# An adaLN transformer block on eight cores: the first key heads in float32, the rotary product left in PSUM, weight splits on VectorE

## The chip, the cores and the metric

The kernel runs on all 8 cores of one Trainium2 chip, each core on its own 256 tokens; no core waits for another. The metric is the device time of the slowest core in microseconds. In the profile PE is TensorE's matmul, PEld its weight load, DVE is VectorE, ACT is ScalarE, POOL is GpSimd, SP is SyncE (which here only issues DMAs).

## What is computed

```python
mod = (silu(c) @ wmod).reshape(B, 6, 1, -1)          # sa, ca, ga, sb, cb, gb
ga, gb = sign(g) * maximum(abs(g), 0.25)             # the two gates
h = layernorm(x) * (1 + ca) + sa
x = x + ga * attention(h)     # 32 query heads, 8 key/value heads of 128, rotary
                              # positions, causal window of 128, output projection wo
h = layernorm(x) * (1 + cb) + sb
x = x + gb * (w3 @ (silu(w1 h + b1) * (w2 h + b2)) + b3)
```

x is 2 x 1024 tokens of width 512, everything is float32.

## The kernel before

Each core has three token tiles of 128: one halo tile in front of its two own. All weights come as 46 pieces of 128 x 1024 (`PIECES`), which SyncE loads in order into five staging buffers (`stage`). Products are made by `mm3`: a float32 number is held as an upper part rounded to float32r and a lower part that is the rest, and a product is three matmuls (upper by upper, upper by lower, lower by upper). So each weight piece is split: ScalarE casts it to the upper part (`split`, L591), and then the lower part is the subtraction `stage - upper`, on VectorE (L794) or, for the six pieces in `POOL_SPLITS`, on GpSimd (L1141). The split parts lie in a ring of nine (`wr`). The same is done for h (cast L676, subtraction `h_lo` L896) and for every attention result (`result_hi` L620, `result_lo` L843) and probability tile (`p_hi`, `p_lo`).

**Start.** x is normalised (`xhat`), transposed by TensorE into four PSUM banks and turned into `h32` by ScalarE (L673, one block of 128 channels at a time), as soon as VectorE has made that block's columns of `mod` (L851, L905). The first projection is the first four key heads for all four blocks k (`wk0`, pieces 0 and 1, loaded in four halves): it waits for `h_done` (h_lo) and for `pool_lo`, since here ScalarE casts the half piece (`split_first`) and GpSimd subtracts it (L1136). VectorE also casts the masks `tri` to `swapped` there. SyncE reuses the staging buffers of pieces 0 and 1 for pieces 5 and 6 when GpSimd has split them.

**Jobs.** A job is one projection: ("K", head), ("Q", group, pair of heads) or ("V", tile, part). `FIRST_JOBS` come first: K0 to K3, Q(0,0), Q(0,1), V(1,0), V(0,0), Q(1,0). Then there are 16 slots, one for each unit of attention (`UNITS`: a key head and one of the two tiles); slot u does `SLOT_JOBS[u]`, mostly one Q job and in slots 0, 1, 3, 5, 6, 7, 9, 10, 11 a second job (`EXTRA`). A job's result lies in a PSUM bank (`BANK`); from slot 0 on the jobs take pP1 and pP0 in turn, so that a job reuses the bank of the job before the last (`bank_free`). Q(1,0) takes the bank of K2.

**Rotary.** For K and Q jobs ScalarE copies the bank to `rB` with its halves swapped (`swap`, L606 and L607), GpSimd multiplies that by the sines in place (`sines`, L1115), VectorE multiplies the bank by the cosines into `rA` (`cosines`, L803) and adds both into `kT` or `qT` (`rope_add`, L813). The bank is free when the cosine product is made.

**Order in a slot.** Every engine has its instructions in a fixed order, written out by hand. TensorE: scores(u), transposes of unit u - 1, the slot's jobs, `out_proj` of an earlier unit, P times V of u - 1 (from slot 8 on: of u - 2, after the scores). scores(u) waits until ScalarE has made the exponentials of u - 1 (`u_exp`, L636). VectorE: result_lo, merge and row maximum (which the exponentials need), p_lo, a split, the first job's cosines, reciprocal, a split, the second job's, then the additions of the slot's jobs, further splits, and two `mod_block` for later columns of mod (L851). GpSimd: two masks of probabilities (L1102), the normalisation in some slots, the sines, the splits.

**Tables.** ScalarE's function tables are loaded automatically ahead of the first use of a function that the loaded set lacks: Silu at the start, Exp at the first exponentials, Silu again at `silu(0)` in the feed-forward part.

Of the kernel before, what the change touches and what calls it, by code (L numbers as in the profile page):

```python
# [7 lines left out]
P = 128  # L8
# [48 lines left out]
POOL_SPLITS = [12, 16, 35, 37, 40, 42]  # L57
# [75 lines left out]
def split_count(n):  # L133

    if n in POOL_SPLITS:
        return KT + POOL_SPLITS.index(n) + 1
    return n - 1 - sum(m < n for m in POOL_SPLITS)

# [6 lines left out]
def build(nc, c_in, xs_in, mods_in, wts_in, b12_in, b3_in, tabs_in, hneg_in, out):  # L145
    with ExitStack() as ctx:
# [46 lines left out]
        rs = sb("rs", [P, 2, G], F32)  # L193

# [9 lines left out]
        rA2 = over("rA2", "pr", 0, [P, 2, 512], F32)  # L204
# [31 lines left out]
        wk0_s = [sem(f"pool_loaded{i}") for i in range(KT)]  # L236
        w_in = [sem(f"w_loaded{i}") for i in range(STAGES)]
        wk0_hi, pool_lo = sem("wk0_hi"), sem("pool_lo")
# [35 lines left out]

        def rope_a(r):
            return rA[:, ROPE_BUF[r], :] if ROPE_BUF[r] < 2 else rA2[:, ROPE_BUF[r] - 2, :]
# [38 lines left out]
        def _(pe):  # L315
# [6 lines left out]
            def bank_free(j):  # L322
# [4 lines left out]
                if before[0] == "V":  # L327
                    pe.wait_ge(v_done, VALUE[before] + 1)
                else:
                    pe.wait_ge(rope_cos, ROPE[before] + 1)  # L330
# [81 lines left out]
            def out_proj(u):  # L412
# [4 lines left out]
                if g == 0:  # L417

                    pe.wait_ge(rope_cos, ROPE[(("Q", 1, 0), ("K", 3))[t]] + 1)
# [23 lines left out]
            for k in range(KT):  # L443
                pe.wait_ge(h_done, k + 1)
                pe.wait_ge(pool_lo, k + 1)
                for h in range(4):
                    piece, at = ("wk0", k // 2), (k % 2) * 512 + h * DH
                    last = mm3(bank(h)[:, 0:TOK], part_of(piece, 0, at, DH), part_of(piece, 1, at, DH),
                               hT[:, 0, k, :], hT[:, 1, k, :], k == 0, k == KT - 1)
                    if k == KT - 1:  # L450
                        last.then_inc(job_pe, 1)
            pe.sem_inc(w_free, 2)
            for name in FIRST_JOBS[4:]:
                project(name)

            def gate_rows():
                pe.wait_ge(gate_bc, 1)
                pe.wait_ge(rope_cos, len(ROPES))
# [126 lines left out]
        def _(act):  # L585
# [7 lines left out]
            def split_first(k):  # L593
                act.wait_ge(wk0_s[k], 16)
                at = slice((k % 2) * 512, (k % 2) * 512 + 512)
                nc.scalar.copy(wr[:, k // 2, 0, at], stage[:, k // 2, at]).then_inc(wk0_hi, 1)

# [65 lines left out]
            nc.scalar.activation(csil[:], csil[:], ACT.Silu).then_inc(c_row, 1)  # L663
            for t in range(TILES - 1):
# [3 lines left out]
            for k in range(KT):  # L668
                split_first(k)

# [6 lines left out]
                if k == KT - 1:  # L677
                    split(2)
# [92 lines left out]
            result_hi(14)  # L771
            p_hi(15)
# [16 lines left out]
        def _(dve):  # L789
# [7 lines left out]
            def cosines(name):  # L797
# [3 lines left out]
                if ROPE_BEFORE[r] is not None:  # L801
                    dve.wait_ge(rope_done, ROPE_BEFORE[r] + 1)
                nc.vector.tensor_tensor(rope_cols(name, rope_a(r)), rope_cols(name, bank(JOB[name])), rope_table(name, 0), ALU.mult  # L803
                                        ).then_inc(rope_cos, 1)

            def rope_add(name):
# [6 lines left out]
                nc.vector.tensor_tensor(rope_target(name), rope_source(name, rope_a(r)), rope_source(name, rope_b(r)), ALU.add  # L813
# [58 lines left out]

            stats(0)
# [25 lines left out]
            for k in range(KT):  # L899
# [7 lines left out]
                if k == 1:  # L907

                    dve.wait_ge(consts, 5)
                    for a in range(2):  # L910
                        nc.vector.tensor_copy(swapped[0:64, a, :], tri[0:64, a, 0:64])
                        nc.vector.tensor_copy(swapped[64:128, a, :], tri[64:128, a, 64:128])
# [182 lines left out]
        def _(pool):  # L1095
# [36 lines left out]
            for k in range(KT):  # L1132

                pool.wait_ge(wk0_hi, k + 1)
                at = slice((k % 2) * 512, (k % 2) * 512 + 512)
# [141 lines left out]
```

## Time and profile before

| | |
|---|---|
| median of 3 runs | 250.37 us (249.99 to 250.94) |
| profiled execution | 247.82 us, of which 246.3 us from the first to the last instruction of the slowest core (core 4) |
| span of the eight cores | 242.7 to 246.3 us |
| busy: PE, PEld | 215.6 us (88%), 190.2 us (77%) |
| busy: DVE, ACT, POOL | 183.7 us (75%), 151.7 us (62%), 104.2 us (42%) |
| mean granted TensorE clock, core 4 | 0.950 of 2.4 GHz |

The profile is one execution on the slowest core, its times are microseconds from the start of the span. The granted clock is that of TensorE as a share of 2.4 GHz: 0.5 is the lower of its two levels, 1.2 GHz. A matmul of float32 operands shows as two instructions, one of float32r operands as one. Matmuls overlap, so the time of one is read from the distance of their starts. Wait rows name the instruction that waited and the one that released it; an engine that waits and is needed by nobody costs nothing.

### The profile page before, as it was taken

The numbers are of one execution on the slowest core, as the hardware profiler recorded it, in microseconds if no ns is written. First come the engines' busy times: TensorE is split into PE (matmuls) and PEld (weight loads), VectorE is DVE, ScalarE is ACT, GpSimd is POOL, SyncE is SP. The second block draws the span as 40 slices with busy tenths as digits, with TensorE's granted clock in tenths as the row PEclk, the third lists the DMA queues.
The fourth block names the chain that finished last, engine by engine and source line by source line (L and its number), as shares of the span: only waits on it lengthen the run. The fifth ranks groups of instructions, "written<-read, shape, count | busy, mean of one in ns | idle before, by whom it ended". The sixth has DMA issues, their size and how long they took to land.

```text
span 246.3 us, 4440 instructions; the slowest of 8 cores (242.7 to 246.3 us)
## 1 busy us (share of the span) xinstructions
PE 215.6 (88%) x1234; PEld 190.2 (77%) x1234; DVE 183.7 (75%) x293; ACT 151.7 (62%) x351; POOL 104.2 (42%) x91
## 2 busy tenths in 40 slices
PE   6337998979969987999979999999986998899994
PEld 6227997959849886989979899998975876667684
DVE  0579899839999289958769778697989976686334
ACT  2265868486974867487777878958475575053210
POOL 2245147226762474325142342438685774405000
PEclk9855999999979997999999999999999799999999
DMA  6999972522557403663743723724363610000002
GB/s 77 218 333 326 283 247 79 170 86 85 170 136 212 170 19 101 212 192 92 246 143 115 240 100 105 240 88 144 112 171 117 204 66 0 4 1 0 0 0 88
DMA packets 12234, 33.20 MB, mean 135 GB/s; under 512 B 1457, under 2 KB 2225, under 8 KB 12210
## 3 DMA queue, kind: packets, MB, share of 16 engines
q1 hardware_dynamic: 9328, 27.79, 36.3%
q10 hardware_dynamic: 2882, 5.12, 7.5%
q8 instruction: 11, 0.18, 0.3%
q14 instruction: 13, 0.11, 0.1%
HBM read 32.38 MB, written 0.52 MB: 134 GB/s over the span
## 4 chain that ended last, share of the span: by engine, by line
PE 56%; DVE 12%; ACT 11%; issue 10%; DMA 5%; POOL 2%; SPq 2%; ACTq 1%; DVEq 0%; POOLq 0%
PE pP L318 7%; PE pP L320 7%; PE pP L319 7%; PE pS L383 6%; PE pY L318 6%; PE pY L320 5%; PE pY L319 5%; DMA mod_first<-wmod_blocks 4%; ACT pr L636 4%; PE pAv L318 3%; PE pAv L319 3%; PE pAv L320 2%; ACT rB L607 2%; PE pTr L407 2%; ACT wr L591 2%
## 5 line engine op out<-in xcount | busy, mean ns | idle before, releaser
L1102 POOL TENSOR_SCALAR_AFFINE_SELECT pm<-pT 128x512 fp32r<-128x512 f32 x32 | 35.6, 1112 | 60.9 <-ACT pT L627 34.6
L794 DVE TENSOR_TENSOR wr<-stage,wr 128x1024 fp32r<-128x1024 f32 x38 | 49.9, 1318 | 7.8 <-ACT wr L591 7.6
L591 ACT CAST wr<-stage 128x1024 fp32r<-128x1024 f32 x44 | 46.0, 1054 | 0.1
L318 PE MATMUL pP<-hT,wr 128*128 128x256 f32 (+1 forms) x128 | 39.0, 304 | 4.7 <-DVE hT L896 4.7
L320 PE MATMUL pP<-hT,wr 128*128 128x256 f32 (+1 forms) x128 | 37.8, 295 | 0.0
L319 PE MATMUL pP<-hT,wr 128*128 128x256 f32 (+1 forms) x128 | 37.8, 295 | 0.0
L318 PE MATMUL pY<-wr,oT 128*128 128x512 f32 x64 | 26.4, 413 | 4.6 <-DVE oT L843 4.5
L383 PE MATMUL pS<-kT,qT 128*128 128x192 f32 x128 | 24.1, 332 | 7.0 <-ACT pr L636 7.0
L636 ACT ACTIVATE pr<-pS,mx 128x128 f32<-128x128 f32 x64 | 22.7, 367 | 9.9 <-DVE mx L834 9.6
L383 PEld LDWEIGHTS pS<-kT,qT 128*128 128x128 f32 x128 | 21.2, 190 | 9.8 <-issue 9.1
L318 PEld LDWEIGHTS pP<-hT,wr 128*128 128x128 f32 x128 | 24.6, 193 | 5.1 <-issue 5.1
L1115 POOL TENSOR_TENSOR rB<-rB,tabQ 128x512 f32<-128x512 f32 x16 | 22.9, 1435 | 9.6 <-ACT rB L607 9.4
L320 PE MATMUL pY<-wr,oT 128*128 128x512 f32 x64 | 26.2, 410 | 0.0
L319 PE MATMUL pY<-wr,oT 128*128 128x512 f32 x64 | 26.1, 408 | 0.0
L319 PEld LDWEIGHTS pP<-hT,wr 128*128 128x128 f32 x128 | 24.7, 193 | 0.0
L320 PEld LDWEIGHTS pP<-hT,wr 128*128 128x128 f32 x128 | 24.6, 192 | 0.0
L620 ACT CAST oT<-pAv 128x512 fp32r<-128x512 f32 x16 | 9.4, 587 | 18.7 <-PE pAv L320 18.6
L606 ACT COPY rB<-pP 64x512 f32<-64x512 f32 (+1 forms) x19 | 10.5, 551 | 14.9 <-PE pP L320 14.7
L318 PEld LDWEIGHTS pY<-wr,oT 128*128 128x128 f32 x64 | 12.5, 195 | 7.4 <-issue 5.1
L813 DVE TENSOR_TENSOR qT<-rA,rB 128x512 f32<-128x512 f32 x16 | 16.8, 1062 | 0.9 <-POOL rB L1115 0.7
L1141 POOL TENSOR_TENSOR wr<-stage,wr 128x1024 fp32r<-128x1024 f32 x6 | 16.6, 2771 | 0.4 <-issue 0.4
L1115 POOL TENSOR_TENSOR rB<-rB,tabK 128x384 f32<-128x384 f32 x8 | 9.5, 1193 | 16.1 <-ACT rB L607 16.1
(204 smaller groups left out, 518.2 us busy)
## 6 DMA issues: line engine op xcount, KB each, us to landing
stage<-weight_pieces SPq DMA_DIRECT2D x44, 512.0 KB, 4.1
mod_late<-wmod_blocks ACTq DMA_DIRECT2D x16, 256.0 KB, 3.7
mod_first<-wmod_blocks SPq DMA_DIRECT2D x8, 256.0 KB, 9.3
stage<-weight_pieces SPq DMA_DIRECT2D x4, 256.0 KB, 10.0
xs<-x_tiles SPq DMA_DIRECT2D x3, 256.0 KB, 8.1
tabK<-rope_tables SPq DMA_DIRECT2D x1, 384.0 KB, 10.4
csil<-c_row ACTq DMA_DIRECT2D x1, 256.0 KB, 7.9
tabQ<-rope_tables SPq DMA_DIRECT2D x1, 256.0 KB, 12.4
```

Source lines behind the costliest of these rows:

```text
L318: nc.tensor.matmul(o, hi_l, hi_r, start=start, stop=False, skip_group_check=True)
L319: nc.tensor.matmul(o, hi_l, lo_r, start=False, stop=False, skip_group_check=True)
L320: return nc.tensor.matmul(o, lo_l, hi_r, start=False, stop=stop, skip_group_check=True)
L383: last = nc.tensor.matmul(pS[:, window(a, hp):window(a, hp) + 192], q, kT[:, g, ks], start=True, stop=True, skip_group_check=True)
L591: nc.scalar.copy(wr[:, n % RING, 0, :], stage[:, n % STAGES, :]).then_inc(w_hi, 1)
L606: nc.scalar.copy(rope_b(r, slice(0, 64))[:, 0:cols], o[64:128, 0:cols])
L636: last = nc.scalar.activation(pr[:, u % 2, i, :], pS[:, at:at + P], ACT.Exp, bias=mx[:, u % 2, i:i + 1], accum_out=sums[:, u % 2, i:i + 1])
L794: nc.vector.tensor_tensor(wr[:, n % RING, 1, :], stage[:, n % STAGES, :], wr[:, n % RING, 0, :], ALU.subtract).then_inc(w_lo, 1)
L813: nc.vector.tensor_tensor(rope_target(name), rope_source(name, rope_a(r)), rope_source(name, rope_b(r)), ALU.add).then_inc(rope_done, 1)
L1102: last = nc.gpsimd.affine_select(out=pm[:, part], in_=pT[:, part], compare_op=op, fill=0.0, base=0, pattern=[[0, G], [sign, P]], channel_m ...
L1115: nc.gpsimd.tensor_tensor(x, x, rope_table(name, 1), ALU.mult).then_inc(rope_sin, 1)
L1141: nc.gpsimd.tensor_tensor(wr[:, n % RING, 1, :], stage[:, n % STAGES, :], wr[:, n % RING, 0, :], ALU.subtract).then_inc(pool_lo, 1)
```

## The change

Five edits. The first four key heads are made by float32 matmuls of the staged weights and `h32`, one for three, and neither is split for it; TensorE then waits for the lower part of h once, before Q(0,0), and SyncE reuses those two staging buffers when TensorE has read them. The cosine product overwrites its bank, the addition reads it there, and the bank is free when the addition is done (`rope_done` in place of `rope_cos`). `POOL_SPLITS` is empty: VectorE makes all lower parts of weights. Two small activations on a spare tile put the table loads of Exp and Silu earlier in ScalarE's order. The masks are cast to `swapped` at the start of VectorE's work.

```diff
-POOL_SPLITS = [12, 16, 35, 37, 40, 42]
+POOL_SPLITS = []
...
-        rA2 = over("rA2", "pr", 0, [P, 2, 512], F32)
...
                 else:
-                    pe.wait_ge(rope_cos, ROPE[before] + 1)
+                    pe.wait_ge(rope_done, ROPE[before] + 1)
...
-                    pe.wait_ge(rope_cos, ROPE[(("Q", 1, 0), ("K", 3))[t]] + 1)
+                    pe.wait_ge(rope_done, ROPE[(("Q", 1, 0), ("K", 3))[t]] + 1)
...
             for k in range(KT):
-                pe.wait_ge(h_done, k + 1)
-                pe.wait_ge(pool_lo, k + 1)
+                pe.wait_ge(ln_act, k + 1)
+                pe.wait_ge(wk0_s[k], 16)
                 for h in range(4):
-                    piece, at = ("wk0", k // 2), (k % 2) * 512 + h * DH
-                    last = mm3(bank(h)[:, 0:TOK], part_of(piece, 0, at, DH), part_of(piece, 1, at, DH),
-                               hT[:, 0, k, :], hT[:, 1, k, :], k == 0, k == KT - 1)
+                    at = (k % 2) * 512 + h * DH
+                    last = nc.tensor.matmul(bank(h)[:, 0:TOK], stage[:, k // 2, at:at + DH], h32[:, k, :], start=k == 0,
+                                            stop=k == KT - 1, skip_group_check=True)
                     if k == KT - 1:
                         last.then_inc(job_pe, 1)
+                if k == 1:
+                    last.then_inc(wk0_used, 1)
             pe.sem_inc(w_free, 2)
+            pe.wait_ge(h_done, KT)
             for name in FIRST_JOBS[4:]:
                 project(name)
...
-            def split_first(k):
-                act.wait_ge(wk0_s[k], 16)
-                at = slice((k % 2) * 512, (k % 2) * 512 + 512)
-                nc.scalar.copy(wr[:, k // 2, 0, at], stage[:, k // 2, at]).then_inc(wk0_hi, 1)
...
             nc.scalar.activation(csil[:], csil[:], ACT.Silu).then_inc(c_row, 1)
+
+            nc.scalar.activation(spare[:, 0:1], ones32[:, 0:1], ACT.Exp)
             for t in range(TILES - 1):
...
             for k in range(KT):
-                split_first(k)
-
                 act.wait_ge(ln_tr, k + 1)
...
             result_hi(14)
+            nc.scalar.activation(spare[:, 1:2], ones32[:, 0:1], ACT.Silu)
             p_hi(15)
...
                 dve.wait_ge(rope_swap, r + 1)
-                if ROPE_BEFORE[r] is not None:
-                    dve.wait_ge(rope_done, ROPE_BEFORE[r] + 1)
-                nc.vector.tensor_tensor(rope_cols(name, rope_a(r)), rope_cols(name, bank(JOB[name])), rope_table(name, 0), ALU.mult
-                                        ).then_inc(rope_cos, 1)
+                x = rope_cols(name, bank(JOB[name]))
+                nc.vector.tensor_tensor(x, x, rope_table(name, 0), ALU.mult).then_inc(rope_cos, 1)
...
-                nc.vector.tensor_tensor(rope_target(name), rope_source(name, rope_a(r)), rope_source(name, rope_b(r)), ALU.add
+                nc.vector.tensor_tensor(rope_target(name), rope_source(name, bank(JOB[name])), rope_source(name, rope_b(r)), ALU.add
                                         ).then_inc(rope_done, 1)
...
+            dve.wait_ge(consts, 5)
+            for a in range(2):
+                nc.vector.tensor_copy(swapped[0:64, a, :], tri[0:64, a, 0:64])
+                nc.vector.tensor_copy(swapped[64:128, a, :], tri[64:128, a, 64:128])
             stats(0)
...
-                if k == 1:
-
-                    dve.wait_ge(consts, 5)
-                    for a in range(2):
-                        nc.vector.tensor_copy(swapped[0:64, a, :], tri[0:64, a, 0:64])
-                        nc.vector.tensor_copy(swapped[64:128, a, :], tri[64:128, a, 64:128])
...
-            for k in range(KT):
-
-                pool.wait_ge(wk0_hi, k + 1)
-                at = slice((k % 2) * 512, (k % 2) * 512 + 512)
-                nc.gpsimd.tensor_tensor(wr[:, k // 2, 1, at], stage[:, k // 2, at], wr[:, k // 2, 0, at], ALU.subtract
-                                        ).then_inc(pool_lo, 1)
...
                 if n - STAGES < 2:
-                    sp.wait_ge(pool_lo, 2 * (n - STAGES) + 2)
+                    sp.wait_ge(*((wk0_used, 1), (job_pe, 4))[n - STAGES])
                 else:
                     wait_split(sp, n - STAGES)
```

## Rows read from the trace of the kernel before

**Rows 1.** TensorE's waits, whole span: us in total, times, longest.

```profile
PE pS L383 <- ACT pr L636: 7.0, 6, 2.2
...
PE pP L318 <- DVE hT L896: 4.7, 1, 4.7
PE pY L318 <- DVE oT L843: 4.5, 2, 2.3
...
PE pAv L318 <- POOL pm L1102: 0.6, 1, 0.6
```

**Rows 2.** Windows: length, PE, PEld, DVE, ACT, POOL busy, clock, DMA share, GB/s.

```profile
19.90:23.40 3.50, 3.41 (x11) 3.44 (x12) 3.50 (x9) 2.38 (x4) 1.72 (x2) 0.50 0.98 349
23.40:30.10 6.70, 6.70 (x40) 6.70 (x39) 6.11 (x9) 5.43 (x8) 1.71 (x2) 0.99 0.94 295
53.70:58.70 5.00, 4.96 (x37) 4.80 (x38) 4.24 (x5) 2.85 (x4) 4.32 (x3) 1.00 0.23 77
70.20:75.20 5.00, 4.94 (x15) 3.94 (x16) 4.65 (x6) 3.68 (x13) 2.75 (x2) 0.66 0.78 177
```

**Rows 3.** Timeline of GpSimd and VectorE: start, us, engine, line, operation.

```profile
66.36 2.39 POOL L1141 TENSOR_TENSOR wr<-stage,wr 128x1024 fp32r<-128x1024 f32 x1 [0.40 <-issue]
...
66.43 2.74 DVE L813 TENSOR_TENSOR kT<-rA,rB 128x384 f32<-128x384 f32 x1
...
171.50 4.43 DVE L813 TENSOR_TENSOR qT<-rA,rB 128x512 f32<-128x512 f32 x2 [0.70 <-POOL rB L1115]
...
182.57 2.89 DVE L851 SCALAR_TENSOR_TENSOR mod_late<-mod_late,csil 128x512 f32<-128x512 f32 x1
```

**Rows 4.** Single lines, whole span: ns least/median/most, first and last start.

```profile
L813 DVE TENSOR_TENSOR qT<-rA,rB x16: 676/1052/2878, 38.0 to 173.0; 128x512 f32<-128x512 f32 x16
L813 DVE TENSOR_TENSOR kT<-rA,rB x8: 543/654/2748, 31.3 to 161.5; 128x384 f32<-128x384 f32 x8
...
L843 DVE TENSOR_TENSOR oT<-pAv,oT x16: 676/680/692, 69.1 to 215.6; 128x512 fp32r<-128x512 f32 x16
...
L794 DVE TENSOR_TENSOR wr<-stage,wr x38: 1208/1217/2026, 26.9 to 220.2; 128x1024 fp32r<-128x1024 f32 x38
...
L896 DVE TENSOR_TENSOR hT<-h,hT x4: 557/1058/1572, 19.2 to 25.3; 128x384 fp32r<-128x384 f32 x4
```

**Rows 5.** Timeline at the first key matmul.

```profile
14.81 0.67 ACT L673 ACTIVATE h<-pS,modc 128x384 f32<-128x384 f32 x1
...
17.58 1.18 DVE L912 CAST swapped<-tri 64x64 uint8<-64x64 f32 x1
...
19.99 0.66 PE L318 MATMUL pP<-hT,wr 128*128 128x384 f32 x1 [4.69 <-DVE hT L896]
```

**Rows 6.** The chain that ended last, scores(0): start, us, what.

```profile
45.28 1.30 PE pS L383 x8
```

**Rows 7.** Timeline: first matmuls of Q(1,0), Q(2,0), Q(2,1), and VectorE's additions.

```profile
42.17 0.36 PE L318 MATMUL pY<-hT,wr 128*128 128x256 f32 x1 [0.73 <-DVE wr L794]
...
55.59 0.36 PE L318 MATMUL pP<-hT,wr 128*128 128x256 f32 x1
...
56.67 2.22 DVE L813 TENSOR_TENSOR qT<-rA,rB 128x512 f32<-128x512 f32 x2
...
64.81 0.36 PE L318 MATMUL pP<-hT,wr 128*128 128x256 f32 x1
65.44 1.07 DVE L813 TENSOR_TENSOR qT<-rA,rB 128x512 f32<-128x512 f32 x1
```

**Rows 8.** DMA issues of 18 to 20 us: size, us to landing (piece 5).

```profile
stage<-weight_pieces SPq DMA_DIRECT2D x1, 512.0 KB, 11.1
```

**Rows 9.** Timeline: the Exp load, and scores that waited for exponentials.

```profile
50.80 1.28 ACT L636 ACT_TABLE_LOAD   x1
...
53.74 1.54 PE L383 MATMUL pS<-kT,qT 128*128 128x192 f32 x8 [1.54 <-ACT pr L636]
...
127.66 1.54 PE L383 MATMUL pS<-kT,qT 128*128 128x192 f32 x8 [1.56 <-ACT pr L636]
```

More of the change, by code:

```diff
@@ L135, in split_count @@
     if n in POOL_SPLITS:
-        return KT + POOL_SPLITS.index(n) + 1
+        return POOL_SPLITS.index(n) + 1
     return n - 1 - sum(m < n for m in POOL_SPLITS)
@@ L193, in build @@
         rs = sb("rs", [P, 2, G], F32)
+        spare = sb("spare", [P, 2], F32)
         mod_first = over("mod_first", "early", 0, [P, 2 * KT, D], F32)
@@ L235, in build @@
         m_late_s = [sem(f"mod_late_loaded{i}") for i in range(2)]
-        wk0_s = [sem(f"pool_loaded{i}") for i in range(KT)]
+        wk0_s = [sem(f"wk0_loaded{i}") for i in range(KT)]
         w_in = [sem(f"w_loaded{i}") for i in range(STAGES)]
-        wk0_hi, pool_lo = sem("wk0_hi"), sem("pool_lo")
+        wk0_used, pool_lo = sem("wk0_used"), sem("pool_lo")
         w_hi, w_lo, w_free = sem("w_hi"), sem("w_lo"), sem("w_free")
@@ L273, in bank @@
             return [pP0, pP1, pY0, pY1, pAv, pTr][BANK[j]]
-        def rope_a(r):
-            return rA[:, ROPE_BUF[r], :] if ROPE_BUF[r] < 2 else rA2[:, ROPE_BUF[r] - 2, :]
         def rope_b(r, rows=slice(0, P)):
@@ L457, in gate_rows @@
                 pe.wait_ge(gate_bc, 1)
-                pe.wait_ge(rope_cos, len(ROPES))
+                pe.wait_ge(rope_done, len(ROPES))
                 pe.wait_ge(v_done, len(VALUE))
@@ L676, in _ @@
                 nc.scalar.copy(hT[:, 0, k, :], h32[:, k, :]).then_inc(ln_hi, 1)
-                if k == KT - 1:
-                    split(2)
+            split(2)
             split(3)
```

## The prediction, made before the change was run

> **What bounds the kernel now.** I read the waits of TensorE first. Its matmuls fill most of the span, so what can be won is what it waits for and what it does at half clock; work on another engine counts only where it ends such a wait. From the first key matmul on, the waits that matter are 4.7 us ahead of that matmul, 7.0 us in six waits of scores for exponentials, 4.5 us in two waits of out_proj for result_lo, and 0.6 us for a mask [rows 1]. Next the granted clock by windows: the key projection starts at half speed (11 matmuls in 3.41 us, against 40 in 6.70 us later); after the 1.54 us wait at 53.7 the clock stayed whole, after the 2.34 us wait at 70.2 it was 0.66 over 5 us, which is 3.4 us at half speed, so 1.7 us lost [rows 2]. The two other waits over 2 us, 2.1 before 93.8 and 2.2 before 189.7, are followed by the same.
>
> The timeline of VectorE and GpSimd says what is late before them. While GpSimd does a weight subtraction of 2.39 us at 66.36, VectorE's key addition, begun 0.07 us later, takes 2.74 us; at 171.5 two additions take 4.43 us together, at 182.57 a modulation block takes 2.89 us [rows 3]. Over the whole run such an addition, all its operands in SBUF, took 0.54 to 2.75 us (keys) and 0.68 to 2.88 us (queries), while result_lo, with one operand in PSUM, took 0.68 us every time [rows 4]. So GpSimd's subtractions stretch VectorE's all-SBUF work, and this makes most of TensorE's late waits.
>
> **The change part by part.**
>
> *Key heads in float32.* Keys now begin when the first block of h32 is there: 14.81 + 0.67, so 15.6 instead of 19.99; the casts of `swapped` (one took 1.18 us) go to VectorE's idle time before x has landed, and h_lo is waited for only by Q(0,0) [rows 5]. Price: scores are float32, and eight instructions of 192 columns (four matmuls of two) take 1.30 us [rows 6]; 384 columns make 0.65 us a matmul at full clock, 1.3 at half. Sixteen take 10.4 us whole, 20.8 us half; the 48 of before took 10.06 us (to 30.05), a third of that at half clock [rows 2]. If the clock returns after 3.5 us of steady work, as it did before, 2.7 matmuls are done by 19.1 and 13.3 more take 8.65: the keys end near 27.7, 2.3 us earlier. Bounds: 26.0 and 36.4.
>
> What is late next is VectorE. Q(1,0) waited 0.73 us at 42.17 for the lower part of weight piece 6 [rows 7]. VectorE saves four casts there, stretched h_lo (median 1.06, least 0.56 us [rows 4]), one stretched modulation block and a few additions; my replay of its queue brings that piece 2.8 us forward (between 0 and 4.4). But Q(1,0) takes the PSUM bank of K2, which is now held until K2's addition, and value_lo and that addition (0.68 and 0.54) stand behind the piece: net **-1.6 us**. Pieces 5 and 6 are requested later (5 after the second key block, about 22.5 instead of 18.8; 6 after all keys), and SyncE's queue behind them with it. Before, piece 5 took 11.1 us to land because the queues were full [rows 8]; behind the same transfers it lands within 0.5 us of before, ahead of ScalarE's use. If that cover is gone, at most the 3.7 us of the later request come back. The four half-piece casts and subtractions of ScalarE and GpSimd vanish; both waited there.
>
> *Tables.* The Exp load took 1.28 us between the swap of Q(1,1) and the first exponentials, and TensorE waited 1.54 us for these [rows 9]. The load moves to ScalarE's wait for the second LayerNorm offset; it delays one xhat by 0.6 us, hidden by the one after. Of the wait some 0.25 stays: **-1.3 us** (0 to -1.54). The Silu load ran while TensorE did the second up projection, and the multiplication behind it needs that too: nothing. In its new place it delays p_hi(15) by 0.3 us, under out_proj. The Trainium skill (ScalarE: Activation LUTs, What ACT_TABLE_LOAD costs) adds a drain of about 1.38 us to a load of 1.28 us. The trace shows no room for it: from the load's end (52.08) to the scores at 53.74 are 1.66 us, and the four exponentials fill them; by the page the whole 1.54 us would go, 0.25 more.
>
> *Product stays in PSUM.* An addition from PSUM is not in the trace. Nearest is result_lo, 0.68 us at 512 columns; at worst it costs the present medians, 1.05 and 0.65 [rows 4]. I take 0.68 and 0.55. The cosine product writes PSUM instead of SBUF; no row has that form, I take no change, at worst the 0.37 us to that 1.05 for each of 24, mostly off the path. The Trainium skill (SBUF — State Buffer, Who interferes with whom) says that a VectorE instruction with two SBUF inputs contends with GpSimd's reads, and one with a single SBUF input does not. The durations of [rows 4] agree; the page speaks against the moved weight subtractions, which have two.
>
> The price is the bank. A projection two jobs later now waits for rope_done, where an addition stands behind a second job's work in VectorE's queue; behind the waiting projection stand all TensorE's matmuls. Three places, from [rows 7]:
> - Q(1,0), counted.
> - Q(2,0) needs Q(1,1)'s bank. TensorE is ready 1.85 us after scores(1) start (53.74 to 55.59). The additions start at 56.67 and need 1.3 now: 4.3 us after scores(1). **+2.4 us**, and at that length the clock falls: **+1.7 us**.
> - Q(2,1) needs Q(2,0)'s. TensorE is ready at 64.81, the addition starts at 65.44 and needs 0.68: **+1.4 us**.
> In the other two-job slots out_proj and P times V stand between, and the addition ends close to the need; I charge nothing, and at worst half a microsecond in each of six.
>
> *Weight subtractions.* Six of GpSimd's 2.4 to 3.3 us go to VectorE at 1.21 us, its least and nearly its median (worst 2.03, against GpSimd's other reads) [rows 4]. That VectorE's neighbours are no longer stretched is worth more: the key addition at 66.43 falls from 2.74 to 0.55 (1.0 us net of the subtraction), and with Q(2,1) itself late, result_lo(0) is ready: **-2.3 us** and its clock **-1.7 us**. The same one slot pair later: **-2.1** and **-1.7 us**. The mask wait of 0.6 falls too, since TensorE comes later: **-0.6 us**. Near the end: of the 7.0 us for exponentials 1.54 and 1.56 are those at 53.7 and 127.7 [rows 9], the second of which stays, 0.3 is a small one, and 3.6 lie between 179 and 199, with 1.7 of clock: 5.3 us. VectorE was stretched there by 3.1 and 2.2 us [rows 3], and gets four subtractions, 4.9 us. So it stays almost full; a replay of its queue puts the last three row maxima 1.7, 3 and 3.9 us earlier and leaves a wait of about 0.75 us plus the start: **-4.0 us** (0 to -5.3).
>
> Sum: -1.6 - 1.3 + 2.4 + 1.7 - 0.6 + 1.4 - 2.3 - 1.7 - 2.1 - 1.7 - 4.0 = -9.8 us. The profiled execution took 247.82 us (span 246.3), so it becomes 238.0. The median of the runs is 250.37, 2.55 above; I move it by the same: 240.6 us.
>
> **Rivals.**
> 1. *The Q(2,0) wait stays short*, the clock whole, and VectorE's last stretch gives all 5.3 us: -9.8 - 1.7 - 1.3 = 237.6. For it: the waits after which the clock fell were 2.1 to 2.3 us, little less than my 2.4, and each term of that may be off. Against: the sum is above them.
> 2. *VectorE becomes the bound.* The six subtractions take as much of its time as the stretching did, and half of the 11.8 us that the relief gives (2.3, 1.7, 2.1, 1.7 and 4.0) comes back as waits: -9.8 + 5.9 = -3.9 us, 246.5. For it: VectorE has little room, in 23.4 to 30.1 it was busy 6.1 of 6.7 us [rows 2]. Against: 1.21 is below the 2.2 us that each stretching cost.
> 3. *The keys stay at half clock* to their end, 36.4: 6.3 us after 30.05. The first term turns from -1.6 to about +5.4, and 247.6 results. Against: the clock came back within steady work before.
> 4. *Slower: the held bank.* Every projection after a two-job slot (nine) waits over 2 us for the addition and loses the clock with it, 3.8 us each. The two charged above take 5.5 with one clock fall; three more such waits cost 11.4 and the change is slower. It needs the additions 2 us later than the replay has them, as when GpSimd's sines come late. Against: sines lose their rival subtractions.
> 5. *Nothing comes of it:* gains and waits cancel, 250.4.
>
> **How the numbers follow.** Chances: forecast 0.45 (its own range 238.5 to 244), rival 1 0.18, rival 2 0.18, rival 3 0.06, rival 4 0.08, rival 5 0.05. Half a per cent (1.25 us) is about what a measurement of this kernel can tell from no change. Faster: 0.45 + 0.18 + 0.18 + 0.04 of rival 3 = 0.85; same 0.05 + 0.02 = 0.07; slower 0.08. The range takes in rivals 1 and 2 with a microsecond about them, 236.5 to 247.0, and leaves out 0.19.
>
> **What would show it.** Right: the first key matmul near 15.6 with float32 durations, keys ending near 27.7; no table load before the first exponentials; additions at 0.55 and 0.68 whatever GpSimd does; a new wait of Q(2,0) on VectorE's addition of about 2.4 us with half clock behind it; no waits of out_proj on result_lo; shorter waits of scores after 179. Wrong: keys at half clock to their end, additions still stretched, new waits on rope_done in the later slots too, or VectorE full from 60 on with the same waits under other names.

## The result, and the profile after

The changed kernel took 243.61 us (median of 4 runs, 241.97 to 245.0) beside 250.31 us for the kernel before on the same chip: a ratio of 0.9722 (95% interval 0.9643 to 0.98). It is 6.7 us faster where 9.8 were forecast. The time lies at the upper end of the forecast's own range (238.5 to 244). Two later measurements of the same kernel gave 241.27 us (ratio 0.9739, 0.9681 to 0.9796) and 240.77 us (0.9691, 0.9645 to 0.9738), beside a kernel before of 247.4 and 247.99 us; within their intervals the three ratios agree. The record numbers the chips of these two 0 and 9, and gives no number for the first; they are called the first, the second and the third chip here.

The profiled execution took 245.0 us, with a span of 242.2 us on core 3 (cores 235.5 to 242.2). TensorE's waits, in the columns of [rows 1]:

```profile
PE pP L315 <- DVE qT L806: 4.3, 3, 2.5
PE pS L380 <- ACT pr L631: 2.6, 4, 1.6
...
PE pTr L404 <- POOL pr L1099: 1.2, 2, 0.8
...
PE pTr L404 <- ACT pr L646: 0.4, 1, 0.4
```

Against [rows 1] the waits for h_lo (4.7 us), for result_lo (4.5) and for the mask (0.6) are gone, and scores wait 2.6 us instead of 7.0. In their place stand 4.3 us for VectorE's additions (L806). The timeline of TensorE says where, and answers to [rows 5, 7, 9]: the first key matmul, the first of Q(0,0), Q(1,0), scores(1), Q(2,0), Q(2,1), the first of out_proj, scores(8) and scores(15).

```profile
16.25 2.26 PE L445 MATMUL pP<-h,stage 128*128 128x384 f32 x3 [0.43 <-ACT h L668]
...
28.31 0.66 PE L315 MATMUL pAv<-hT,wr 128*128 128x256 f32 x1
...
41.61 0.39 PE L315 MATMUL pY<-hT,wr 128*128 128x256 f32 x1
...
51.99 0.40 PE L380 MATMUL pS<-kT,qT 128*128 128x192 f32 x1 [0.25 <-ACT pr L631]
...
56.57 0.55 PE L315 MATMUL pP<-hT,wr 128*128 128x256 f32 x1 [2.48 <-DVE qT L806]
...
68.41 0.36 PE L315 MATMUL pP<-hT,wr 128*128 128x256 f32 x1 [1.62 <-DVE qT L806]
...
71.36 0.40 PE L315 MATMUL pY<-wr,oT 128*128 128x512 f32 x1
...
125.30 0.40 PE L380 MATMUL pS<-kT,qT 128*128 128x192 f32 x1 [1.57 <-ACT pr L631]
...
194.19 0.40 PE L380 MATMUL pS<-kT,qT 128*128 128x192 f32 x1 [0.49 <-ACT pr L631]
```

VectorE's lines, as in [rows 4]: nanoseconds least, median and most, first and last start.

```profile
L806 DVE TENSOR_TENSOR qT<-pP,rB x13: 678/682/693, 55.6 to 172.5; 128x512 f32<-128x512 f32 x13
L806 DVE TENSOR_TENSOR kT<-pP,rB x6: 545/556/558, 29.7 to 160.1; 128x384 f32<-128x384 f32 x6
...
L789 DVE TENSOR_TENSOR wr<-stage,wr x44: 1214/1222/2062, 25.8 to 216.0; 128x1024 fp32r<-128x1024 f32 x44
...
L797 DVE TENSOR_TENSOR pP<-pP,tabQ x13: 686/699/700, 50.4 to 169.8; 128x512 f32<-128x512 f32 x13
```

The addition with its first operand in PSUM is nowhere stretched: at most 0.558 and 0.693 us. The product in place costs 0.699 us. The split of a weight piece stays at 1.22 us by the median, and still reaches 2.06.

Windows, columns as in [rows 2]: the clock is the number behind POOL.

```profile
24.00:38.00 14.00, 14.00 (x73) 11.46 (x72) 11.61 (x15) 10.40 (x17) 5.01 (x4) 0.81 0.72 255
...
56.50:61.50 5.00, 4.93 (x29) 4.96 (x30) 2.57 (x4) 0.40 (x1) 1.50 (x1) 0.70 0.39 129
71.30:76.30 5.00, 5.00 (x26) 4.28 (x26) 3.66 (x6) 4.59 (x15) 2.76 (x2) 1.00 0.67 228
```

Behind the wait of Q(2,0) the clock falls (0.70 over 5 us), while at out_proj, 0.66 before [rows 2], it is whole. What the prediction did not have is the first row: 0.81 where the kernel before had 1.00 in the same window.

ScalarE's timeline has the Exp load in its new place: it begins 0.02 us behind one activation, and the next starts 0.01 us behind it. Piece 5 lands 6.5 us after its request instead of 11.1 [rows 8].

```profile
9.13 0.63 ACT L658 ACTIVATE csil<-csil 128x512 f32<-128x512 f32 x1 [5.95 <-DMA csil<-c_row]
9.78 1.28 ACT L660 ACT_TABLE_LOAD   x1
11.07 0.20 ACT L660 ACTIVATE spare<-ones 128x1 f32<-128x1 f32 x1
11.18 0.80 ACT L663 ACTIVATE xhat<-xs,mv 128x512 f32<-128x512 f32 x1
```

```profile
stage<-weight_pieces SPq DMA_DIRECT2D x1, 512.0 KB, 6.5
```

Cut at the first matmuls of scores(u), the sum can be read stage by stage. "First chip" is core 3 above; "second chip" is the slowest core (2) of the changed kernel's profile there; both are differences to core 4 of the kernel before, in us.

| stage | predicted | first chip | second chip |
|---|---|---|---|
| start to scores(0) | -1.6 | -0.5 | 0.0 |
| scores(0) to scores(1): Exp load | -1.3 | -1.3 | -1.3 |
| to scores(2): Q(2,0) +2.4 +1.7, mask -0.6 | +3.5 | +2.9 | +3.1 |
| to scores(3): Q(2,1) +1.4, out_proj -2.3 -1.7 | -2.6 | -1.7 | -1.7 |
| to scores(5): out_proj -2.1 -1.7 | -3.8 | -3.0 | -3.2 |
| to scores(12) | 0 | +3.3 | +0.5 |
| to scores(15): exponentials | -4.0 | -4.4 | -4.6 |
| to TensorE's end | 0 | +0.6 | +0.5 |
| sum | -9.8 | -4.1 | -6.7 |

### The profile page after: what moved, and what is told of

Its sections match the earlier page's. It is cut to its first block, busy times and chain, and to the rows that moved or that the text cites. A ratio compares the mean times of both kernels' runs of the same rounds, so it can differ in the third digit from the quotient of the medians.

```text
span 242.2 us, 4375 instructions; the slowest of 8 cores (235.5 to 242.2 us)
## 1 busy us (share of the span) xinstructions
PE 219.5 (91%) x1218; PEld 190.1 (78%) x1218; DVE 170.5 (70%) x299; ACT 149.1 (62%) x349; POOL 81.3 (34%) x81
## 4 chain that ended last, share of the span: by engine, by line
PE 72%; ACT 7%; issue 7%; DVE 6%; DMA 4%; POOL 2%; ACTq 1%; DVEq 0%; SPq 0%; POOLq 0%
PE pP L315 10%; PE pP L317 9%; PE pP L316 9%; PE pS L380 7%; PE pY L315 6%; PE pY L316 5%; PE pY L317 5%; DMA xs<-x_tiles 4%; PE pAv L315 3%; PE pAv L317 3%; PE pAv L316 3%; PE pP L445 3%; PE pTr L404 2%; PE pY L445 2%; ACT pr L631 2%
## 5 line engine op out<-in xcount | busy, mean ns | idle before, releaser
L789 DVE TENSOR_TENSOR wr<-stage,wr 128x1024 fp32r<-128x1024 f32 x44 | 55.3, 1263 | 10.7 <-ACT wr L591 10.5
L1093 POOL TENSOR_SCALAR_AFFINE_SELECT pm<-pT 128x512 fp32r<-128x512 f32 x32 | 32.9, 1029 | 70.6 <-ACT pT L622 47.5
L315 PE MATMUL pP<-hT,wr 128*128 128x256 f32 (+1 forms) x120 | 37.1, 309 | 4.3 <-DVE qT L806 4.3
L316 PE MATMUL pP<-hT,wr 128*128 128x256 f32 (+1 forms) x120 | 35.9, 299 | 0.0
L317 PE MATMUL pP<-hT,wr 128*128 128x256 f32 (+1 forms) x120 | 35.9, 299 | 0.0
L315 PEld LDWEIGHTS pP<-hT,wr 128*128 128x128 f32 x120 | 24.3, 203 | 5.0 <-issue 5.0
L1106 POOL TENSOR_TENSOR rB<-rB,tabQ 128x512 f32<-128x512 f32 x16 | 23.2, 1451 | 13.7 <-ACT rB L602 13.6
L380 PE MATMUL pS<-kT,qT 128*128 128x192 f32 x128 | 24.7, 337 | 2.6 <-ACT pr L631 2.6
L315 PE MATMUL pY<-wr,oT 128*128 128x512 f32 x64 | 25.8, 402 | 0.1
L380 PEld LDWEIGHTS pS<-kT,qT 128*128 128x128 f32 x128 | 22.1, 196 | 4.8 <-issue 3.9
L316 PE MATMUL pY<-wr,oT 128*128 128x512 f32 x64 | 25.4, 397 | 0.0
L317 PE MATMUL pY<-wr,oT 128*128 128x512 f32 x64 | 25.4, 397 | 0.0
L316 PEld LDWEIGHTS pP<-hT,wr 128*128 128x128 f32 x120 | 24.4, 203 | 0.0
L317 PEld LDWEIGHTS pP<-hT,wr 128*128 128x128 f32 x120 | 24.2, 202 | 0.0
L601 ACT COPY rB<-pP 64x512 f32<-64x512 f32 (+1 forms) x19 | 10.5, 551 | 20.5 <-PE pP L317 20.3
L1106 POOL TENSOR_TENSOR rB<-rB,tabK 128x384 f32<-128x384 f32 x8 | 8.1, 1011 | 28.1 <-ACT rB L602 28.1
L797 DVE TENSOR_TENSOR pP<-pP,tabQ 128x512 f32<-128x512 f32 x13 | 9.1, 697 | 8.2 <-ACT rB L602 8.1
L317 PEld LDWEIGHTS pY<-wr,oT 128*128 128x128 f32 x64 | 12.3, 192 | 2.7
L315 PEld LDWEIGHTS pY<-wr,oT 128*128 128x128 f32 x64 | 12.3, 193 | 2.4 <-issue 0.3
```

The costliest lines, as they stand in the source:

```text
L315: nc.tensor.matmul(o, hi_l, hi_r, start=start, stop=False, skip_group_check=True)
L316: nc.tensor.matmul(o, hi_l, lo_r, start=False, stop=False, skip_group_check=True)
L317: return nc.tensor.matmul(o, lo_l, hi_r, start=False, stop=stop, skip_group_check=True)
L380: last = nc.tensor.matmul(pS[:, window(a, hp):window(a, hp) + 192], q, kT[:, g, ks], start=True, stop=True, skip_group_check=True)
L601: nc.scalar.copy(rope_b(r, slice(0, 64))[:, 0:cols], o[64:128, 0:cols])
L789: nc.vector.tensor_tensor(wr[:, n % RING, 1, :], stage[:, n % STAGES, :], wr[:, n % RING, 0, :], ALU.subtract).then_inc(w_lo, 1)
```

## The experiments

Three things were open: whether 0.81 belongs to the float32 keys; why the front gave nothing; and which edit earns the gain. Beside the times stands the same cut: the start of the first key matmul, then the length of each stage ("to scores(0)" from that matmul, "2 to 3" from scores(2) to scores(3)), as medians over the eight cores in us.

| kernel | first key | to scores(0) | 0 to 1 | 1 to 2 | 2 to 3 | 3 to 5 | 5 to 12 | 12 to 15 |
|---|---|---|---|---|---|---|---|---|
| before | 19.0 | 25.7 | 8.6 | 9.4 | 11.3 | 23.5 | 70.7 | 28.6 |
| changed, first chip | 15.3 | 28.2 | 7.3 | 12.3 | 11.2 | 20.5 | 71.7 | 24.1 |
| changed_again | 15.0 | 27.5 | 7.3 | 11.7 | 11.2 | 19.8 | 71.2 | 24.1 |
| keys_only | 15.5 | 27.4 | 8.6 | 9.4 | 11.3 | 23.5 | 70.7 | 27.6 |
| keys_split | 16.8 | 26.3 | 7.3 | 12.5 | 11.2 | 19.5 | 71.2 | 24.3 |
| rope_in_sbuf | 15.2 | 27.5 | 7.3 | 9.4 | 10.2 | 19.5 | 70.8 | 24.5 |
| pool_splits | 15.4 | 27.6 | 7.3 | 12.5 | 11.2 | 21.9 | 71.2 | 25.4 |
| adds_early | 15.2 | 28.0 | 7.3 | 8.3 | 10.8 | 19.5 | 70.8 | 23.2 |
| k2_early | 15.1 | 26.1 | 7.4 | 11.7 | 11.2 | 20.4 | 71.2 | 24.1 |
| both_early_again | 15.3 | 25.8 | 7.3 | 8.3 | 10.8 | 19.5 | 70.7 | 23.2 |
| both_early_split | 16.7 | 25.1 | 7.3 | 8.3 | 10.8 | 19.5 | 70.7 | 23.2 |

**keys_split: the first edit undone.** The changed kernel, with the first key heads by `mm3` and split weights again.

```diff
...
-                    last = nc.tensor.matmul(bank(h)[:, 0:TOK], stage[:, k // 2, at:at + DH], h32[:, k, :], start=k == 0,
...
+                    last = mm3(bank(h)[:, 0:TOK], part_of(piece, 0, at, DH), part_of(piece, 1, at, DH),
...
```

> The changed kernel with the first four key heads again as three float32r matmuls of split parts (half-piece casts on ScalarE, half-piece subtractions on GpSimd, waits on h_lo); the other four edits stay. Theory A (the float32 keys bring the granted clock of 0.81 that the changed kernel shows on every core from about 24 to 42 us): no such stretch here, the keys start near 18 us and end near 28.5, Q(1,0) near 41, time 242 to 245 us, within 1% of the changed kernel. Theory B (the other edits make TensorE denser, and the density brings 0.81): the stretch is there as well, and the time is 245 to 247 us.

Measured: 240.93 us, ratio 0.9727 (0.9688 to 0.9765): the changed kernel's own ratio. Without the edit the keys begin at 16.8, against 19.0 before, so the other edits alone bring more than half of the earlier start; keys_only, below, begins at 15.5 without them, so the two gains overlap. scores(0) start at 43.3 us (median over the cores) instead of 42.8 on the second chip, too little to show in the time. No stretch at 0.81.

**keys_only: the first edit alone, in the kernel before.**

```diff
...
-                    last = mm3(bank(h)[:, 0:TOK], part_of(piece, 0, at, DH), part_of(piece, 1, at, DH),
...
+                    last = nc.tensor.matmul(bank(h)[:, 0:TOK], stage[:, k // 2, at:at + DH], h32[:, k, :], start=k == 0,
...
```

> The kernel before with only the float32 keys from staged weights (and the later requests of pieces 5 and 6); product in rA, six subtractions on GpSimd, the table loads and the mask casts where they were. Theory A: granted clock 0.81 for some 15 us from about 24 to 26 us on, and the gain of the early keys goes into it: 249 to 250.5 us. Theory B: clock whole after the first rise, keys end 2 us earlier than before, 248 us.

Measured: 246.15 us, ratio 0.9912 (0.9888 to 0.9937). Alone it earns about 2 us: scores(0) start at 42.2 us (median over the cores) instead of 44.9, and the stage 12 to 15 is 1.0 us shorter. On its slowest core (1), though, Q(1,0) waited 1.86 us for the lower part of piece 6, the clock fell behind it, and scores(0) came at 45.39, beside 45.12 on core 4 of the kernel before. No stretch at 0.81, so float32 matmuls alone do not bring it.

**zero_keys.** The first four key heads read zeros in place of h32 and come out as zeros, so all values behind them differ.

```diff
...
-                    last = nc.tensor.matmul(bank(h)[:, 0:TOK], stage[:, k // 2, at:at + DH], h32[:, k, :], start=k == 0,
+                    last = nc.tensor.matmul(bank(h)[:, 0:TOK], stage[:, k // 2, at:at + DH], zero[:], start=k == 0,
...
```

> The changed kernel, but the float32 matmuls of the first four key heads read a tile of zeros in place of h32 (at the same moments, so these heads come out as zero). Theory A in the form that it is the current drawn by float32 products: no 0.81 in 24 to 42, keys end near 26.5 to 27.5, slowest core 2 to 4 us shorter than the changed kernel. Theory C (it is the number of passes or the early full clock, whatever the data): 0.81 from 24 to 42 as in the changed kernel, same span within 1 us.

Measured: 238.83 us in one run, no 0.81. Its neighbours on that chip had none either, so it tells nothing about the data's part in it. Nor is the part of the type of product known: round_keys, with three float32r matmuls of the unsplit operands in place of each float32 one, gave no time.

**changed_again: the changed kernel on a second chip.** By the record this is chip 0; keys_split, keys_only and zero_keys ran on chip 10, so the condition of the expectation was not met.

> The changed kernel as it is, on the chip on which keys_split, keys_only and zero_keys ran without any long stretch of 0.81. Theory A (0.81 belongs to the float32 keys inside the changed kernel): the stretch from 24 to 42 us is there, ratio to the kernel before 0.970 to 0.975. Theory D (0.81 belongs to the chip or the moment of the first measurement, whatever the keys): no long stretch of 0.81, and the ratio falls to 0.960 to 0.967, near the forecast's 0.961.

Measured: 241.27 us, ratio 0.9739 (0.9681 to 0.9796), no stretch at 0.81. So the changed kernel does not bring 0.81 by itself; chip and moment are not told apart. Neither theory held whole: the stretch was gone as in theory D, but the ratio did not fall with it. Its slowest core (2) shows the front. VectorE's and TensorE's timelines there:

```profile
37.77 1.84 DVE L789 TENSOR_TENSOR wr<-stage,wr 128x1024 fp32r<-128x1024 f32 x1
39.53 0.68 DVE L814 TENSOR_TENSOR vS<-pP,vS 128x512 fp32r<-128x512 f32 x1
40.13 0.54 DVE L806 TENSOR_TENSOR kT<-pY,rB 128x384 f32<-128x384 f32 x1
...
40.93 0.55 PE L315 MATMUL pY<-hT,wr 128*128 128x256 f32 x1 [2.59 <-DVE kT L806]
41.28 0.41 PE L316 MATMUL pY<-hT,wr 128*128 128x256 f32 x1
41.49 0.41 PE L317 MATMUL pY<-hT,wr 128*128 128x256 f32 x1
```

Q(1,0) stands behind piece 6, value_lo and K2's addition, as predicted, and starts at 40.93. But TensorE, through with its keys four microseconds earlier (Q(0,0) at 26.06, before at 30.07), was ready 2.59 us sooner. After that wait its matmuls lie 0.21 us apart instead of 0.12 for more than half of the job: half clock, 4.12 us from the first to the last start of 24 against 2.83 before. Scores(0) then come at 45.17, where the kernel before has 45.12. On six of the other cores the wait was 0.9 to 1.4 us and the clock stayed whole (2.82 or 2.83 us); on core 7 it was 1.95, and 4.24 us followed.

What makes the wait long on these two cores is VectorE beside GpSimd once more. Its subtraction for `dT` (L919), all in SBUF and ahead of K2's work, took 2.31 us on cores 2 and 7, where GpSimd's sines had begun before it, and 1.22 on the other six, where they began after it; on core 2 piece 6 took 1.84 us besides, against 1.21 to 1.33 on the others. First GpSimd and VectorE on core 2, then VectorE and GpSimd on core 0, which waited 0.92 us:

```profile
31.85 1.78 POOL L1106 TENSOR_TENSOR rB<-rB,tabQ 128x512 f32<-128x512 f32 x1 [2.20 <-ACT rB L602]
32.41 2.31 DVE L919 TENSOR_TENSOR dT<-d,dT 128x1024 fp32r<-128x1024 f32 x1
...
32.42 1.22 DVE L919 TENSOR_TENSOR dT<-d,dT 128x1024 fp32r<-128x1024 f32 x1
32.48 2.31 POOL L1106 TENSOR_TENSOR rB<-rB,tabQ 128x512 f32<-128x512 f32 x1 [2.82 <-ACT rB L602]
```

In changed_third the cores divide in the same way: the three with 1.22 us waited 0.94 or 0.95 us, the five with 2.32 waited 1.1 to 1.8. So moving the weight subtractions away does not free VectorE from GpSimd; the sines remain.

**adds_early: the additions of two-job slots ahead of the second job.** GpSimd does the first job's sines ahead of its normalisation; the two moves were not run apart.

```diff
                 recip(u)
+                if jobs:
+                    for name in to_add:
+                        rope_add(name)
+                    to_add = []
...
```

> The changed kernel with VectorE's additions right behind the reciprocal in the slots with two jobs, and GpSimd's sines of the slot's first job ahead of its normalisation, so that the bank is free before TensorE wants it. If the waits of Q(2,0) and Q(2,1) for the addition (2.5 and 1.6 us, and the half clock behind the first) are what the held bank costs: both waits are gone, no half clock near 56, 4 to 6 us below the changed kernel. Rival (the wait only moves, to the exponentials or to the split behind the additions): less than 1.5 us.

Measured: 234.95 us, ratio 0.9479 (0.9419 to 0.954). Stage 1 to 2 falls from 11.0 or 12.5 us to 8.3 on every core, and no core falls to half clock there. The waits of its slowest core name what is left: the front's, the exponentials', and one that came back.

```profile
PE pY L315 <- DVE kT L806: 2.5, 1, 2.5
PE pS L380 <- ACT pr L631: 2.3, 4, 1.6
...
PE pY L315 <- DVE oT L836: 1.2, 1, 1.2
```

With Q(2,1) on time, out_proj waits 1.1 to 1.3 us for result_lo again, on every core, which is why 2 to 3 is only 0.4 us shorter than in the changed kernel. Of the 2.3 us that the kernel before waited there, about half was gone in the changed kernel because Q(2,1) came 1.6 us late.

**rope_in_sbuf: the second edit undone.** The product goes to `rA` again, and the bank is free when it is made.

```diff
-                    pe.wait_ge(rope_done, ROPE[before] + 1)
+                    pe.wait_ge(rope_cos, ROPE[before] + 1)
...
-                x = rope_cols(name, bank(JOB[name]))
-                nc.vector.tensor_tensor(x, x, rope_table(name, 0), ALU.mult).then_inc(rope_cos, 1)
+                nc.vector.tensor_tensor(rope_cols(name, rope_a(r)), rope_cols(name, bank(JOB[name])), rope_table(name, 0), ALU.mult
+                                        ).then_inc(rope_cos, 1)
```

> The changed kernel with the cosine product again in SBUF and the bank free at the product; everything else as changed. No waits for additions (4.3 us and 1.7 us of half clock less), but additions stretched again by GpSimd's sines and masks (medians 1.05 and 0.65 instead of 0.68 and 0.55, some near 2). If the held bank costs more than the shorter additions give: 2 to 5 us below the changed kernel. If the shorter additions are worth more: above it.

Measured: 237.35 us, ratio 0.9577 (0.9524 to 0.963), below the changed kernel's interval. Stage 1 to 2 is 9.4 as before, 2 to 3 is 1.0 us and 8 to 9, inside 5 to 12, 0.5 us shorter than in the changed kernel: the held bank costs 1.6 us there where the clock stays whole and 3.1 where it falls, 3.1 to 4.6 in all. The front is as long as in the changed kernel, since Q(1,0) waits for piece 6 instead (first row, slowest core), and out_proj waits 1.2 to 1.3 us for result_lo as in adds_early. The additions are still stretched at times, without the subtractions (second row, in nanoseconds), and 12 to 15 pays 0.4 us for that.

```profile
PE pY L319 <- DVE wr L793: 1.8, 1, 1.8
```

```profile
L812 DVE TENSOR_TENSOR qT<-rA,rB x16: 675/806/1622, 36.9 to 166.2; 128x512 f32<-128x512 f32 x16
```

**pool_splits: the six subtractions on GpSimd again.**

```diff
-POOL_SPLITS = []
+POOL_SPLITS = [12, 16, 35, 37, 40, 42]
```

> The changed kernel with the six weight subtractions back on GpSimd. By the sum of the prediction the relief of VectorE was worth 11.8 us, in which the additions from PSUM have a share that this run separates: additions cannot be stretched now, so result_lo at 68 and 90 us is not late any more, and only modulation blocks, b12_lo and VectorE's own subtractions beside GpSimd's are stretched. Theory (the moved subtractions give most of it): 5 to 9 us above the changed kernel, waits of out_proj and scores as before. Rival (the additions from PSUM give most of it): within 3 us of the changed kernel, with a wait near 186 to 190 us from the modulation block only.

Measured: 245.02 us, ratio 0.9882 (0.9825 to 0.9939): 3.75 us slower than the changed kernel on the same chip, 2.1 of it in 3 to 5 and 1.3 in 12 to 15. That lies between the two expectations, 5 to 9 and within 3. The timeline of its slowest core shows how (GpSimd's subtraction, then VectorE, then out_proj):

```profile
89.42 2.40 POOL L1125 TENSOR_TENSOR wr<-stage,wr 128x1024 fp32r<-128x1024 f32 x1
...
89.57 0.56 DVE L806 TENSOR_TENSOR kT<-pP,rB 128x384 f32<-128x384 f32 x1
90.04 2.32 DVE L844 SCALAR_TENSOR_TENSOR mod_late<-mod_late,csil 128x512 f32<-128x512 f32 x1
...
92.30 1.10 DVE L844 SCALAR_TENSOR_TENSOR mod_late<-mod_late,csil 128x512 f32<-128x512 f32 x1
...
93.33 0.68 DVE L836 TENSOR_TENSOR oT<-pAv,oT 128x512 fp32r<-128x512 f32 x1
...
94.37 0.47 PE L315 MATMUL pY<-wr,oT 128*128 128x512 f32 x1 [1.43 <-DVE oT L836]
```

The addition with one operand in PSUM passes the subtraction at its full speed; the modulation block behind it, both operands in SBUF, takes 2.32 us instead of 0.69; result_lo is late, and out_proj waits. The stretch has moved one instruction on. The Trainium skill (SBUF — State Buffer, Who interferes with whom) says that a VectorE instruction with two SBUF inputs contends with GpSimd's reads and one with a single SBUF input does not; these rows agree.

**k2_early: K2's product and addition ahead of the first two Q jobs, piece 6 ahead of their additions**, with K2 first for the swaps and sines too.

```diff
+            cosines(("K", 2))
+            rope_add(("K", 2))
             cosines(("Q", 0, 0))
+            split(6)
             rope_add(("Q", 0, 0))
...
```

> The changed kernel with another order ahead of Q(1,0): swap, sines, cosine product and addition of K2, and the subtraction of weight piece 6, come ahead of the work on Q(0,0) and Q(0,1). Theory A: the front gave nothing on the slowest core because TensorE, early with its keys, waits up to 2.6 us for K2's addition at the end of VectorE's queue and falls to half clock behind it (24 matmuls of Q(1,0) in 4.1 us instead of 2.8). Then Q(1,0) starts without a wait near 38.3 on such a core instead of 40.9, at full clock, scores(0) follow 3 to 4 us earlier on it and 0.9 us earlier on the others; the slowest core is 2 to 3.5 us faster than the changed kernel, some 238.5 where that takes 241.3. Theory B: the front is set elsewhere, by the loads or by ScalarE, or the wait moves to scores(0) for the additions of Q(0,0) and Q(0,1); then the time stays within 1 us of the changed kernel's.

Measured: 239.35 us, ratio 0.9652 (0.9598 to 0.9706); changed_third beside it 0.9691 (0.9645 to 0.9738). The times do not part the theories, the traces do. On every core Q(1,0) starts without a wait; on the slowest:

```profile
36.15 0.56 DVE L806 TENSOR_TENSOR kT<-pY,rB 128x384 f32<-128x384 f32 x1 [0.17 <-DVE pY L797]
37.22 1.78 DVE L789 TENSOR_TENSOR wr<-stage,wr 128x1024 fp32r<-128x1024 f32 x1
...
40.02 0.28 PE L315 MATMUL pY<-hT,wr 128*128 128x256 f32 x1
```

From the first key to scores(0) it takes 26.1 us by the median and 26.7 at most, against 26.8 and 27.5 in changed_third, whose cores waited 0.9 to 1.8 us for K2, and 29.8 on the worst core of changed_again. So theory A holds for the mechanism, the wait; that the clock behind it is saved too was not put to the test, since in the profile of changed_third no core had fallen to half clock at Q(1,0). The 2 to 3.5 us for the slowest core did not show.

**changed_third: the changed kernel beside k2_early.**

> The changed kernel itself, beside the three others on one chip. Ratio to the kernel before 0.972 to 0.974 as on the two other chips, near 241.3; 243.6 if the granted clock of 0.81 appears on all cores again.

Measured: 240.77 us, ratio 0.9691 (0.9645 to 0.9738), no 0.81 in the profile.

**both_early, both_early_again and both_early_split.** The two orders together, once with the float32 keys and once with the split ones.

> The same order ahead of Q(1,0), and the additions of two-job slots right behind the reciprocal, as in the kernel adds_early. Theory A: the two gains lie in different stages and add: 235.0 less 2 to 3 us, 232 to 233. Theory B: 234 to 235.

> The kernel both_early with the first four key heads made by three float32r matmuls and split weights again. If VectorE's queue hid the gain of the float32 keys, it shows now that the queue is out of the way: 1 to 2 us slower than both_early. If the float32 keys are worth nothing by themselves, the two agree within 0.7 us.

> The kernel both_early once more, on whichever chip comes. Its undisturbed cores had spans of 227.5 to 229.4 us, those of both_early_split 227.8 to 230.8. Theory A (the float32 keys are worth what scores(0) come earlier by, about 0.5 us): 232 to 233.5, ratio near 0.937. Theory B (the float32 matmuls bring the granted clock of 0.81, as on the first chip): 0.81 on some cores again in most executions, and 240 or more.

Measured: both_early took 249.86 us and has no ratio: in each of its four executions two or more cores had a mean granted clock of 0.81 to 0.89, in the profiled one 0.81 on cores 2 to 5 from 68 to 228 us. The spans of that one (us, mean clock):

```profile
core 1: 228.3 us, clock 0.985
core 2: 245.9 us, clock 0.863
...
core 4: 247.1 us, clock 0.865
...
core 7: 227.5 us, clock 0.984
```

Run again later, with the same chip number on record, as both_early_again it took 233.08 us, ratio 0.936 (0.9319 to 0.9401), 6.4% below the kernel before; no core stood at 0.81 in its profile, and in only two of its six executions had any core a mean clock below 0.97, so theory B did not hold. both_early_split has 233.39 us, ratio 0.9402 (0.9376 to 0.9428). The two intervals overlap: with VectorE's queue out of the way scores(0) come 0.9 us earlier by the median with the float32 keys (41.0 against 41.9), but in the time they are not shown to earn anything, and at most about 1%.

## Why the prediction was right, and where it was wrong

**Right: the mechanisms, most of them with their sizes.** Keys from 15.6: 16.25 on the profiled core, 15.3 by the median. Their end was put at 27.7; Q(0,0) started at 28.31 there, and at 26.06 on the second chip. Additions at 0.55 and 0.68 us: 0.556 and 0.682 by the median. The product in place at no cost: 0.699 against 0.684 us. The table load: 0.25 us of its wait stays, and the stage is 1.3 us shorter on every core. With the drain that the Trainium skill adds (ScalarE: Activation LUTs, What ACT_TABLE_LOAD costs) by estimate the whole 1.54 us would have gone. The rows, which decide, leave no room for one on either side of the load, 0.02 us ahead of it and 0.01 us behind. Q(2,0) waits 2.48 us (2.4), with half clock behind it on six of eight cores of the first chip; Q(2,1) 1.62 (1.4). No wait of out_proj for result_lo, in part because Q(2,1) is late, as the prediction had it; the last scores wait 0.49 or 0.65 (0.75), and the scores' stage gave 4.4 and 4.6 us (4.0). Piece 5 was requested later and cost nothing.

**Wrong: the front, "net -1.6 us".** It gave 0.0 and 0.5 on the slowest cores. The start of Q(1,0) was right (40.93 for 40.6). What failed is the step from that start to the end of the stage: on the second chip TensorE, now ready 2.59 us before it, waits, and pays 1.3 us of half clock (4.12 against 2.83 us) behind the wait. About 0.9 us of that wait is on every core there; the rest is VectorE stretched by the sines. On the first chip TensorE came without a wait, at 41.61, after 14 us at 0.81. The sum charged such a fall at Q(2,0) and left it out here. On the cores whose clock held, the front did come earlier: scores(0) by the median at 42.8 us against 44.9 before. The metric is the slowest core, and on the second chip that was one that fell.

**Wrong: the small waits.** In the other two-job slots "I charge nothing": the second chip has 0.53 us at 89.42 and 0.24 at 128.18 for additions, beside 0.43 at 66.88 for ScalarE's normalisation (L646), and about 0.6 more at the end for GpSimd's (L1099). With the front's 1.6 these come to about 3.4 us, and the second chip's -6.7 misses -9.8 by 3.1; terms that came out better than forecast make up the rest. The stage to scores(3) misses by 0.9 of that: 2.34 us of wait and 1.6 of clock went, 1.62 and 0.43 of new waits came.

**Not foreseen: 0.81.** On the first chip it makes the stage from scores(5) to scores(12) 2.8 us longer than on the second. The ratio was the same there, since the kernel before, too, took 2.3 to 2.9 us more than on the other chips (250.31 against 247.4 and 247.99), though its profiled execution (247.82) had no such stretch. Why is open.

**Right for a part of the reason: "weight subtractions".** The sum gave them 11.8 us. rope_in_sbuf, which has them without the PSUM additions, shows by the medians 1.1 us in 2 to 3, 4.0 in 3 to 5 and 4.1 in 12 to 15: 9.2, and 10.7 from slowest core to slowest core. pool_splits, which has the PSUM additions without them, has 1.6 and 3.2 in the last two. The two reliefs are in part one stretch removed twice, so undoing the subtractions alone costs 3.75 us, not 11.8. On its own account the second edit lost: 241.27 against 237.35 us.

**The rivals.** Rival 1: the clock behind the Q(2,0) wait stayed whole on cores 0, 3, 4 and 7 of the second chip (stage 11.0 us) and fell on 1, 2, 5 and 6 (12.5), after the same 2.48 us; the slowest core decides. The kernel before could have shown as much: its 2.33 us wait for result_lo, the same on all cores, was followed by half clock on cores 3 and 4 only, and [rows 2] are of core 4. Rival 2 in the form given (half of the relief lost) did not occur: the relief came, the loss was elsewhere. Its idea, VectorE as the bound, held in the front. Rival 3: the keys did not stay at half clock. Rival 4: beside the front, the held bank cost 3.1 to 4.6 us, in three places, not nine.

## What to carry to other kernels

An engine made earlier gains only up to the next queue: replay the engine that it then waits for, and charge the clock behind the wait too, on the slowest core. A buffer kept until a later instruction moves that instruction's place in its queue onto the critical path; so a new order belongs to it, which gave 6.3 us here (241.27 to 234.95). Whether the held buffer is worth having under that order is not shown: the new order with the product in SBUF was not run. When two edits remove the same contention, price each with the other already made.

## What the runs showed of the hardware

A granted clock of 0.81, beside 1.00 and 0.5. On the first chip it began on all eight cores at 23 to 25 us, during the float32 matmuls and after 5 to 7 us at 1.00, and ended at 42 to 43 us on cores 0 to 3 and at 38 to 40 on cores 4 to 7, with TensorE busy 14.00 of 14.00 us on core 3; cores 0 to 3 fell to it again later for 3 to 9 us at a time. The other two profiles of the same kernel have no such stretch. In both_early it held on cores 2 to 5 from 68 to 228 us, while cores 0, 1, 6 and 7 stayed at 1.00 with the same program. The Trainium skill (TensorE: Matmul & The Clock Gate, Seeing it yourself) has a limiter that takes a whole die to 13/16, which is 0.81. The level agrees; in this run two cores of each die were held and two were not.

A wait of 2.48 us, the same on all eight cores of the second chip, was followed by half clock on four of them and not on the other four.

The same VectorE subtraction of two SBUF operands (128x1024) took 2.31 us where a GpSimd product had begun ahead of it, and 1.22 us where it began first; there the GpSimd product took 2.12 to 2.35 us, against 1.49 and 1.78 where it came first (changed_again).
